# Output projection of the second attention as three rounded products, one step later

## The chip, the cores and the metric

The kernel runs on one core of a Trainium2 chip. The metric is the time of the whole program on the device in microseconds (us), as the median of three runs. All inputs lie in the chip's memory at the start, and the result of shape 32 x 64 x 256 is written back at the end.

## The reference

The program is a two-layer network on `x` of shape (32, 64, 256) with a context `ctx_2048` of the same shape. Each layer is a cross attention and a mixture of experts, each added to `x`. The change lies in the second attention:

```
x = x + xattn1(layernorm(x), ctx)
  q = x @ wq    (16 heads of 128)        k, v = x @ wk, x @ wv    (4 groups of 128)
  k_ctx, v_ctx = ctx @ wk_ctx, ctx @ wv_ctx
  q, k, k_ctx = rms_norm(...);  rope on q and k
  probs = softmax(q @ [k_ctx, k].T / sqrt(128) + causal mask)     (128 keys for each row)
  out   = (probs @ [v_ctx, v]) reshaped to 2048 columns, @ wo     (2048 x 256)
```

The last product, `out @ wo`, is the output projection.

## The kernel before

The 2048 rows of `x` stay in SBUF as 16 tiles of 128 rows (`x_all`). The stages follow each other as blocks in which each engine has an instruction stream written out by hand; an engine issues its stream in order, and semaphores tie the streams together. The stages are: preparing weights, the first attention, the first experts, `between_layers`, `second_attention`, the row statistics, the second experts.

`between_layers` adds the results of the first experts to `x`. GpSimd issues 16 gathers (L1164), and for each tile VectorE adds what came (L1203) and takes the row statistics of the tile before (L1207). In the same block ScalarE and VectorE split the weights of the projections of q, k and v: ScalarE copies a piece of 1024 columns into a rounded format (float32r, L1177), the high part, and VectorE subtracts it from the whole to get the low part (`low`, L1141; one piece is GpSimd's). A product of such values is then made as high x high, high x low and low x high.

`second_attention` runs as a software pipeline of 64 steps, four for each tile (one for each group of four heads), written as `Turns`: each engine has a function `step(i, j)` that issues, for the step u = 8i + j, parts of several steps at once. The class peels the first turn, loops over the middle ones, and then adds the steps after the last, in which only the late parts exist (the drain). Below, a step is named by its number modulo 4. Step kind 0 projects k, kind 1 projects v, kinds 2 and 3 project q; kind 1 has no rope.

In one step TensorE (L1426 to L1444) issues: the scores of four steps back (`score`, L1386 and L1391), the transposes of the probabilities of five steps back (`turn_probs`, L1400), the first half of the projection of this step (`project`, L1365), the products with the values of five steps back (`values`, L1410), a transpose of the rotated rows, the second half of the projection, the output projection of five steps back (`output`, L1421), and the other transpose of rotated rows (`turn_rope`, L1374).

VectorE (L1600 to L1618) issues in one step: the maxima over the scores (`maxima`, L1575), the copy of the transposed probabilities (`copy_probs`, L1587), the reciprocal of the denominators (L1581), both halves of the rotation (`rotate`, L1558 to L1568; the second half waits for the transpose of rotated rows that TensorE issues last in its step), and in some kinds the addition of `ps_y` to `x_all` (`update`, L1592, kind 0) and the statistics (`take_stats`, L1598, kind 1).

ScalarE copies the attention's output from PSUM to `heads` (`keep_heads`, L1506). The wait of `values` for the copied probabilities, and that of the output projection for the heads, read:

```
pe.wait_ge(probsT_ready, u + 1)
pe.wait_ge(heads_ready, u + 1)
```

The weights `o_w` of the output projection are plain float32, and so are the heads. The compiler makes two matmul instructions from each float32 product, so the four products of a step are eight instructions.

Of the kernel before, what the change touches and what calls it, by code (L numbers as in the profile page):

```python
# [7 lines left out]
F32R = mybir.dt.float32r  # L8
# [5 lines left out]
P = 128  # L14
NB = 32
S = 64
# [1085 lines left out]


def between_layers(nc, x_all, stats, mean_var, rstd, results, gather_at, gate, rope, q_norm, k_norm, tables, mask,
                   q_w, kv_w, loaded, q_parts, kv_parts, load_ahead, live):

# [4 lines left out]
    with ExitStack() as ctx:  # L1113
# [13 lines left out]
        steps = s.sem("rope_steps")  # L1127
        masked = s.sem("mask_made")
        high_made = s.sem("weights_high")
        low_made = s.sem("weights_low")  # L1130

        pieces = [[a[:, 1024 * n:1024 * (n + 1)] for a in group]
# [10 lines left out]
        with nc.Block() as block:  # L1143
# [29 lines left out]
            @block.scalar  # L1173
            def _(act):
                act.wait_ge(loaded, SECOND_ATTENTION_LOADED)
                for whole, high, _ in pieces:
                    nc.scalar.copy(high, whole).then_inc(high_made, 1)  # L1177
                act.wait_ge(eps_done, 1)
                nc.scalar.activation(rstd[:], std[:], ACT.Sqrt).then_inc(sqrt_done, 1)

            @block.vector
            def _(dve):
                for n in range(2):
                    low(dve, n)
                dve.wait_ge(angle_loaded, 64)
                half = DH // 2
                link = Chain(dve, steps)
                link(nc.vector.tensor_scalar(w[:, 0, :], w[:, 0, :], float(DH) ** -0.5, None, ALU.mult))
                for n, row in ((0, 0), (1, 2)):
                    nc.vector.tensor_tensor(tables[:, row, 0, :], w[:, n, :], angle[:, 0, :], ALU.mult)  # L1190

                    for a in range(2):
                        o = 1 - a
                        nc.vector.tensor_tensor(tables[:, row, 1, a * half:(a + 1) * half], w[:, n, o * half:(o + 1) * half],
                                                angle[:, 1, a * half:(a + 1) * half], ALU.mult)
                nc.vector.tensor_copy(tables[:, 1, 0, :], w[:, 1, :])
                nc.vector.memset(tables[:, 1, 1, :], 0.0)
                for n in range(2, 8):
                    if n not in POOL_PIECES:
                        low(dve, n)  # L1200
                for t in range(TILES):
                    dve.wait_ge(gathered[t], 16)
                    nc.vector.scalar_tensor_tensor(x_all[:, t, :], results_got[:, t, :], gate[:, t:t + 1], x_all[:, t, :],  # L1203
                                                   ALU.mult, ALU.add).then_inc(added, 1)
                    if t > 0:
                        dve.wait_ge(added, t)
                        nc.vector.bn_stats(stats[:, t - 1, :], x_all[:, t - 1, :]).then_inc(stats_done, 1)  # L1207
                dve.wait_ge(added, TILES)
                nc.vector.bn_stats(stats[:, TILES - 1, :], x_all[:, TILES - 1, :]).then_inc(stats_done, 1)
                for t in range(TILES):  # L1210
                    dve.wait_ge(stats_done, t + 1)
                    nc.vector.bn_aggr(mean_var[:, t, :], stats[:, t, :]).then_inc(var_done, 1)
                dve.wait_ge(var_done, TILES)
                nc.vector.tensor_scalar(std[:], mean_var[:, :, 1], LN_EPS, None, ALU.add).then_inc(eps_done, 1)
                dve.wait_ge(sqrt_done, 1)
                nc.vector.reciprocal(rstd[:], rstd[:])


def second_attention(nc, ctx_in, rows, ctx_loaded, x_all, stats, mean_var, rstd, ident, q_parts, kv_parts, q_w, kv_w, o_w, tables, mask):

    with ExitStack() as ctx:
# [20 lines left out]
        rden = s.sb("a_rden", [P, 2, 4])  # L1244
        probs = s.sb("a_probs", [P, 2, 4, KEYS])
        probs_T = s.sb("a_probs_T", [P, 2, 4, P])
        heads = s.sb("a_heads", [P, 2, HG, 2, S])
        ps_p = [s.ps(f"a_ps_p{n}", [P, 512]) for n in range(2)]
        ps_r = s.ps("a_ps_r", [P, 512])
        ps_s = s.ps("a_ps_s", [P, 4, KEYS])  # L1250
# [26 lines left out]
        probs_turned = s.sem("a_probs_turned")  # L1277
        probsT_ready = s.sem("a_probsT_ready")
        pv_done = s.sem("a_pv_done")
        heads_ready = s.sem("a_heads_ready")  # L1280
        out_done = s.sem("a_out_done")
        x_updated = s.sem("a_x_updated")
# [14 lines left out]
        with nc.Block() as block:  # L1297
# [40 lines left out]
            def _(pe):  # L1338
# [76 lines left out]
                def output(i, j):  # L1415
                    u, g = BODY1 * i + j, j % GROUPS
                    pe.wait_ge(heads_ready, u + 1)
                    if g == 0:
                        wait(pe, x_updated, 2 * i + j // GROUPS)
                    for h in range(HG):  # L1420
                        last = nc.tensor.matmul(ps_y[:, 0:D], heads[:, j % 2, h].rearrange("p b s -> p (b s)"),  # L1421
                                                o_w[:, HG * g + h, :], start=(g == 0 and h == 0),
                                                stop=(g == GROUPS - 1 and h == HG - 1))
                    last.then_inc(out_done, 1)

                def step(i, j):  # L1426
# [11 lines left out]
                        turn_rows(i, j + 1)  # L1438
                    if exists(i, j):
                        project(i, j, 1)  # L1440
                    if exists(i, j - 5):
                        output(i, j - 5)
                    if exists(i, j - 1) and not is_v(j - 1):
                        turn_rope(i, j - 1, 1)  # L1444

# [5 lines left out]
            def _(act):  # L1451
# [50 lines left out]
                def keep_heads(i, j):  # L1502
                    u, m = BODY1 * i + j, j % 2
                    act.wait_ge(pv_done, u + 1)
                    wait(act, out_done, u - 1)
                    nc.scalar.copy(heads[:, m].rearrange("p h b s -> p b h s"), ps_o[:]).then_inc(heads_ready, 1)  # L1506

                def step(i, j):
                    if exists(i, j - 4):
# [30 lines left out]
            def _(dve):  # L1540
# [42 lines left out]
                def copy_probs(i, j):  # L1583
# [2 lines left out]
                    wait(dve, pv_done, u - 1)  # L1586
                    nc.vector.tensor_copy(probs_T[:, m], ps_pT[:]).then_inc(probsT_ready, 1)  # L1587

                def update(i, j):
                    t = 2 * i + j // GROUPS  # L1590
                    dve.wait_ge(out_done, BODY1 * i + j + 1)
# [8 lines left out]
                def step(i, j):  # L1600
# [11 lines left out]
                        part_rows(i, j + 1)  # L1612
                    if exists(i, j) and not is_v(j):
                        rotate(i, j, 1)
                    if (j - 5) % GROUPS == GROUPS - 1 and exists(i, j - 5):
                        update(i, j - 5)
                    if (j - 6) % GROUPS == GROUPS - 1 and exists(i, j - 6):
                        take_stats(i, j - 6)  # L1618

                normalise_rows(0, 0)  # L1620
                part_rows(0, 0)
# [316 lines left out]
def build(nc, a, out):  # L1938
# [3 lines left out]
    with ExitStack() as ctx:  # L1942
# [67 lines left out]
        with ExitStack() as attention:  # L2010
# [2 lines left out]
            mask = t.sb("mask", [P, 4, S], mybir.dt.bfloat16)  # L2013
            q_parts = [t.sb(f"q_{n}", [P, 2, H1 * DH], F32R) for n in ("high", "low")]
            kv_parts = [t.sb(f"kv_{n}", [P, 4, 2, GROUPS * DH], F32R) for n in ("high", "low")]
            rows = t.sb("a_rows", [P, 2, 2, D])
            ctx_loaded = [t.sem(f"a_ctx_loaded{k}") for k in range(2)]

            def load_second_context(sp):
                for k in range(2):  # L2020
# [1 line left out]
                                 ).then_inc(ctx_loaded[k], 16)  # L2022

            between_layers(nc, x_all, stats, mean_var, rstd, results, gather_at, gate, a["rope"], a["L1_xattn_q_norm_w"],
                           a["L1_xattn_k_norm_w"], tables, mask, q_w, kv_w, second_loaded, q_parts, kv_parts,
                           load_second_context, (second_loaded, *ctx_loaded))
            late.close()
            second_attention(nc, a["ctx_2048"], rows, ctx_loaded, x_all, stats, mean_var, rstd, ident, q_parts, kv_parts,
                             q_w, kv_w, o_w, tables, mask)

        w_gu = [w[:, 0:E * 2 * HID1].rearrange("p (e f) -> p e f", e=E)
                for w in (q_w[:].rearrange("p k n -> p (k n)"), kv_w[:].rearrange("p w k n -> p (w k n)"))]
# [30 lines left out]
```

## Time and profile before

| | |
|---|---|
| time, median of three runs | 1495.88 us (1494.94 to 1497.01) |
| the profiled execution's own time | 1499.85 us |
| its span | 1498.1 us |
| TensorE busy | 1360.9 us, 91% |
| VectorE busy | 889.1 us, 59% |
| ScalarE busy | 887.0 us, 59% |
| GpSimd busy | 640.1 us, 43% |
| output projection (L1421) | 512 matmuls, 122.9 us busy |

The span is the time from the first to the last instruction that the profiler recorded. Busy is the union of an engine's instructions; matmuls are pipelined, so the time that a matmul is shown with is longer than the distance from its start to the start of the next. The profile names tiles by the program's names: `a_ps_y` is the PSUM tile of the output projection, `a_ps_o` that of the products with the values, `a_ps_s` that of the scores, `a_ps_pT` that of the transposed probabilities.

### The profile page before, as it was taken

What the parts mean: (1) busy time and instruction counts of PE and PEld (TensorE: products, weight loads), DVE (VectorE), ACT (ScalarE), POOL (GpSimd) and SP (SyncE); (2) the same over time, 40 slices, a digit from 0 to 9 for tenths busy, and PEclk for the clock granted to TensorE, in tenths of its full rate; (3) what the DMA queues carried; (4) which work ended last, traced back from release to release, by engine and by line L of the source; (5) the groups of instructions that cost most, each with busy time, mean ns of one, the idle gap of its engine ahead of it and who ended that gap; (6) DMA issues with size and microseconds to landing.
All of it is one profiled execution on the core that took longest, in us unless ns stands there. A gap on an engine that the chain in (4) does not pass through costs nothing. (4 is left out here: it accounts for less than half of the span.)

```text
span 1498.1 us, 30655 instructions
## 1 busy us (share of the span) xinstructions
PE 1360.9 (91%) x9436; PEld 1123.5 (75%) x9436; DVE 889.1 (59%) x1819; ACT 887.0 (59%) x2894; POOL 640.1 (43%) x521
## 2 busy tenths in 40 slices
PE   4999999999999869893599999999999985799998
PEld 3766667766667669672478888888888865799998
DVE  5777777777777556225565666656665533544444
ACT  3888888888888433233366666666666643433332
POOL 1565556555656250004465565646565531400000
PEclk9999999999999859996799999999999996899999
DMA  7400000000000213112000000000000003000000
GB/s 245 146 16 19 11 11 20 12 11 11 21 11 2 84 47 122 36 60 74 22 4 5 4 7 4 4 4 4 7 4 1 1 1 116 4 11 11 11 11 11
DMA packets 41131, 44.90 MB, mean 30 GB/s; under 512 B 4368, under 2 KB 38647, under 8 KB 40816
## 3 DMA queue, kind: packets, MB, share of 16 engines
q1 hardware_dynamic: 39536, 40.04, 8.6%
q0 software_dynamic: 1536, 4.13, 0.9%
q8 instruction: 31, 0.51, 0.1%
q14 instruction: 28, 0.23, 0.0%
HBM read 35.83 MB, written 8.39 MB: 30 GB/s over the span
## 5 line engine op out<-in xcount | busy, mean ns | idle before, releaser
L328 POOL TENSOR_TENSOR probs<-probs,rden 128x1024 f32<-128x1024 f32 x128 | 242.6, 1895 | 194.1 <-DVE rden L552 194.0
L472 ACT ACTIVATE probs<-ps_s,neg_max 128x256 f32<-128x256 f32 x512 | 237.4, 487 | 3.0 <-DVE neg_max L539 2.4
L1315 POOL TENSOR_TENSOR a_cos<-a_cos,a_sin 128x512 f32<-128x512 f32 x96 | 124.5, 1297 | 96.0 <-DVE a_sin L1568 96.0
L539 DVE TENSOR_REDUCE neg_max<-ps_s 128x4 f32<-128x1024 f32 x128 | 155.6, 1215 | 3.9 <-PE ps_s L379 2.7
L392 PE MATMUL ps_pT<-ident,probs 128*128 128x128 f32 x1024 | 140.3, 280 | 7.7 <-DVE o_w L546 7.7
L1498 ACT ACTIVATE a_probs<-a_ps_s,a_neg_max 128x128 f32<-128x128 f32 x256 | 90.7, 366 | 82.2 <-DVE a_neg_max L1575 82.2
L405 PE MATMUL ps_o<-o_w,ctx_T 128*64 128x256 f32 x1024 | 138.8, 392 | 0.6 <-ACT heads L487 0.6
L392 PEld LDWEIGHTS ps_pT<-ident,probs 128*128 128x128 f32 x1024 | 110.5, 141 | 26.6 <-issue 11.8
L379 PE MATMUL ps_s<-ctx_split,q_split 64*128 64x256 f32 x1536 | 127.7, 299 | 2.2 <-ACT probs L472 2.2
L1421 PE MATMUL a_ps_y<-o_w,a_heads 128*128 128x256 f32 x512 | 122.9, 383 | 2.9 <-ACT a_heads L1506 2.9
L379 PEld LDWEIGHTS ps_s<-ctx_split,q_split 64*128 64x128 f32 x1536 | 101.0, 189 | 20.5 <-issue 4.2
L1325 POOL TENSOR_TENSOR a_probs<-a_probs,a_rden 128x512 f32<-128x512 f32 x64 | 66.6, 1040 | 116.3 <-DVE a_rden L1581 116.2
L1421 PEld LDWEIGHTS a_ps_y<-o_w,a_heads 128*128 128x128 f32 x512 | 97.4, 191 | 20.3 <-ACT a_heads L1506 4.8
L472 ACT ACTIVATION_READ_ACCUMULATOR probs<-ps_s,neg_max 128x1 f32 x512 | 111.2, 217 | 0.0
L1318 POOL TENSOR_TENSOR a_cos<-a_cos,a_inv_rms 128x512 f32<-128x512 f32 x96 | 99.8, 1040 | 7.5
L405 PEld LDWEIGHTS ps_o<-o_w,ctx_T 128*64 128x64 f32 x1024 | 62.2, 136 | 40.5 <-issue 21.1
L1575 DVE TENSOR_REDUCE a_neg_max<-a_ps_s 128x4 f32<-128x512 f32 x64 | 44.0, 688 | 78.7 <-PE a_ps_s L1391 78.6
L532 DVE TENSOR_TENSOR q_split<-ps_q,q_split 128x256 fp32r<-128x256 f32 x128 | 53.9, 421 | 60.8 <-ACT q_split L465 60.3
L1794 PE MATMUL e_ps_h<-gu_high,e_xT_high 128*128 128x352 f32 x256 | 87.4, 341 | 0.9 <-DVE e_xT_low L1882 0.9
L546 DVE COPY o_w<-ps_pT 128x512 f32<-128x512 f32 x128 | 85.7, 669 | 2.9 <-PE ps_pT L392 2.6
L1892 DVE SCALAR_TENSOR_TENSOR e_hid<-e_act_g,combine,e_ps_h 128x176 f32<-128x176 f32 x128 | 50.9, 398 | 57.6 <-ACT e_act_g L1847 49.4
L1558 DVE TENSOR_REDUCE a_mean_sq<-a_square 128x4 f32<-128x512 f32 x96 | 65.8, 685 | 30.4 <-ACT a_square L1469 28.7
(257 smaller groups left out, 3429.2 us busy)
## 6 DMA issues: line engine op xcount, KB each, us to landing
w<-L_ffn_W SPq DMA_DIRECT2D x4, 1408.0 KB, 11.7
ctx_twice<-ctx SPq DMA_DIRECT2D x32, 128.0 KB, 2.7
x_all<-x SPq DMA_DIRECT2D x4, 512.0 KB, 5.8
ctx_tile<-ctx SPq DMA_DIRECT2D x16, 128.0 KB, 2.0
w<-L_ffn_W SPq DMA_DIRECT2D x2, 1024.0 KB, 15.6
expert_rows<-zero SPq DMA_DIRECT2D x16, 128.0 KB, 5.7
o_w<-L_xattn_wo SPq DMA_DIRECT2D x2, 1024.0 KB, 9.9
q_w<-L_xattn_wq SPq DMA_DIRECT2D x1, 2048.0 KB, 7.5
```

The lines of the kernel that those rows point to most:

```text
L328: nc.gpsimd.tensor_tensor(p3, p3, rden[:, j % 4, :].unsqueeze(2).to_broadcast([P, 4, D]), ALU.mult).then_inc(probs_ready, 1)
L379: last = nc.tensor.matmul(ps_s[:, j % 2, 2 * r + qb, :], q_split[own, j % 4, qp, qb * P:(qb + 1) * P], ctx_split[own, k, b, cp, :], start= ...
L392: last = nc.tensor.transpose(ps_pT[:, r, kb, qb * P:(qb + 1) * P], probs[:, j % 4, 2 * r + qb, kb * P:(kb + 1) * P], ident[:])
L405: last = nc.tensor.matmul(ps_o[r * E0:(r + 1) * E0, :], ctx_T[:, k, kb, b * E0:(b + 1) * E0], probs_T[:, j % 2, r, kb, :], start=(kb == 0) ...
L472: last = nc.scalar.activation(probs[:, j % 4, c, :], ps_s[:, j % 2, c, :], ACT.Exp, bias=neg_max[:, j % 4, c:c + 1], scale=1.0, accum_out= ...
L539: nc.vector.tensor_reduce(neg_max[:, j % 4, :], ps_s[:, j % 2], AX.X, ALU.max, negate=True).then_inc(max_ready, 1)
L546: nc.vector.tensor_copy(probs_T[:, j % 2, 1], ps_pT[:, 1]).then_inc(turned_d, 1)
L1315: nc.gpsimd.tensor_tensor(turned_cos[:, n], turned_cos[:, n], turned_sin[:, n], ALU.add).then_inc(summed_up, 1)
L1318: nc.gpsimd.tensor_tensor(turned_cos[:, n], turned_cos[:, n], inv_rms[:, 2 * (j % 2) + n, :].unsqueeze(2).to_broadcast([P, HG, DH]), ALU.m ...
L1421: last = nc.tensor.matmul(ps_y[:, 0:D], heads[:, j % 2, h].rearrange("p b s -> p (b s)"), o_w[:, HG * g + h, :], start=(g == 0 and h == 0) ...
L1498: last = nc.scalar.activation(probs[:, m, a, :], ps_s[:, a, :], ACT.Exp, bias=neg_max[:, m, a:a + 1], scale=1.0, accum_out=den[:, m, a:a + 1])
L1794: last = nc.tensor.matmul(ps_h[j % 4][:, 0:2 * HID1], xT[r][:, k, c, :], gu_parts[w][:, c, j % E, :], start=(m == 0), stop=(m == 5))
```

## The change

The float32r parts `o_parts` of the output weights are made in `between_layers`: ScalarE makes eight copies of 512 columns behind those of the other weights, and VectorE makes eight subtractions of 512 columns, one ahead of each of the additions of the tiles 4 to 11. In `second_attention` the heads are kept as two parts. ScalarE's copy is the high part; the new `part_heads` of VectorE subtracts it from PSUM and gives the low part, and `heads_ready` is now raised by VectorE. Each of the four products of a step becomes three float32r products. On TensorE `output` is issued for six steps back in place of five. On VectorE, `part_heads` stands behind the second half of the rotation in every step, `update` moves one step later (kind 1) and `take_stats` too (kind 2).

```diff
@@ between_layers, ScalarE and VectorE
                 for whole, high, _ in pieces:
                     nc.scalar.copy(high, whole).then_inc(high_made, 1)
+                for n in range(H1 // 2):
+                    nc.scalar.copy(o_parts[0][:, 2 * n:2 * n + 2, :], o_w[:, 2 * n:2 * n + 2, :]).then_inc(out_high, 1)
...
                 for t in range(TILES):
+                    n = t - 4
+                    if 0 <= n < H1 // 2:
+
+                        dve.wait_ge(out_high, n + 1)
+                        nc.vector.tensor_tensor(o_parts[1][:, 2 * n:2 * n + 2, :], o_w[:, 2 * n:2 * n + 2, :],
+                                                o_parts[0][:, 2 * n:2 * n + 2, :], ALU.subtract)
                     dve.wait_ge(gathered[t], 16)
@@ second_attention
-        heads = s.sb("a_heads", [P, 2, HG, 2, S])
+        heads = [s.sb(f"a_heads_{n}", [P, 2, HG, 2, S], F32R) for n in ("high", "low")]
...
-                    for h in range(HG):
-                        last = nc.tensor.matmul(ps_y[:, 0:D], heads[:, j % 2, h].rearrange("p b s -> p (b s)"),
-                                                o_w[:, HG * g + h, :], start=(g == 0 and h == 0),
-                                                stop=(g == GROUPS - 1 and h == HG - 1))
+                    products = [(h, *parts) for h in range(HG) for parts in ((0, 0), (1, 0), (0, 1))]
+                    for m, (h, r, w) in enumerate(products):
+                        last = nc.tensor.matmul(ps_y[:, 0:D], heads[r][:, j % 2, h].rearrange("p b s -> p (b s)"),
+                                                o_parts[w][:, HG * g + h, :], start=(g == 0 and m == 0),
+                                                stop=(g == GROUPS - 1 and m == len(products) - 1))
...
-                    if exists(i, j - 5):
-                        output(i, j - 5)
+                    if exists(i, j - 6):
+                        output(i, j - 6)
...
-                    nc.scalar.copy(heads[:, m].rearrange("p h b s -> p b h s"), ps_o[:]).then_inc(heads_ready, 1)
+                    nc.scalar.copy(heads[0][:, m].rearrange("p h b s -> p b h s"), ps_o[:]).then_inc(heads_high, 1)
...
+                def part_heads(i, j):
+                    u, m = BODY1 * i + j, j % 2
+                    dve.wait_ge(heads_high, u + 1)
+                    wait(dve, out_done, u - 1)
+                    nc.vector.tensor_tensor(heads[1][:, m].rearrange("p h b s -> p b h s"), ps_o[:],
+                                            heads[0][:, m].rearrange("p h b s -> p b h s"), ALU.subtract).then_inc(heads_ready, 1)
...
                     if exists(i, j) and not is_v(j):
                         rotate(i, j, 1)
-                    if (j - 5) % GROUPS == GROUPS - 1 and exists(i, j - 5):
-                        update(i, j - 5)
+                    if exists(i, j - 5):
+                        part_heads(i, j - 5)
                     if (j - 6) % GROUPS == GROUPS - 1 and exists(i, j - 6):
-                        take_stats(i, j - 6)
+                        update(i, j - 6)
+                    if (j - 7) % GROUPS == GROUPS - 1 and exists(i, j - 7):
+                        take_stats(i, j - 7)
```

The rest of the diff passes `o_w` and `o_parts` to the two functions and makes the tiles.

## Rows read from the trace of the kernel before

**Rows 1.** Windows, one tile's period: us; PE, PEld, DVE, ACT, POOL busy; clock; DMA.
```profile
905.00:935.80 30.80, 30.66 (x178) 26.45 (x177) 19.10 (x41) 20.03 (x65) 18.07 (x16) 1.00 0.01 4
```

**Rows 2.** Timeline, a step of kind 1: start us, us, engine, line, operation; idle before.
```profile
907.11 1.06 PE L1386 MATMUL a_ps_s<-kv_w,q_w 128*128 128x128 f32 x8
907.31 0.69 DVE L1566 TENSOR_TENSOR a_cos<-a_ps_p,rope_tables 128x512 f32<-128x512 f32 x1 [0.85 <-PE a_ps_r L1374]
908.58 0.41 DVE L1592 TENSOR_TENSOR x_all<-x_all,a_ps_y 128x256 f32 x1
908.91 0.68 DVE L1575 TENSOR_REDUCE a_neg_max<-a_ps_s 128x4 f32<-128x512 f32 x1
910.24 1.13 PE L1410 MATMUL a_ps_o<-a_probs_T,kv_w 128*128 128x256 f32 x4
912.22 0.59 ACT L1506 COPY a_heads<-a_ps_o 128x512 f32<-128x512 f32 x1
913.04 1.89 PE L1421 MATMUL a_ps_y<-o_w,a_heads 128*128 128x256 f32 x8
914.76 0.60 PE L1374 MATMUL a_ps_r<-ident,a_cos 128*128 128x128 f32 x4
```

**Rows 3.** Timeline, start of the step of kind 3 in the same tile.
```profile
922.02 1.05 PE L1386 MATMUL a_ps_s<-kv_w,q_w 128*128 128x128 f32 x8
...
923.22 0.69 DVE L1575 TENSOR_REDUCE a_neg_max<-a_ps_s 128x4 f32<-128x512 f32 x1
...
924.85 1.02 PE L1410 MATMUL a_ps_o<-a_probs_T,kv_w 128*128 128x256 f32 x4
```

**Rows 4.** Timeline, start of the step of kind 0 that follows.
```profile
930.14 1.06 PE L1386 MATMUL a_ps_s<-kv_w,q_w 128*128 128x128 f32 x8
...
931.61 0.68 DVE L1575 TENSOR_REDUCE a_neg_max<-a_ps_s 128x4 f32<-128x512 f32 x1
...
932.97 1.11 PE L1410 MATMUL a_ps_o<-a_probs_T,kv_w 128*128 128x256 f32 x4
```

**Rows 5.** Groups of instructions, a subtraction of this form: count | busy, mean ns | idle.
```profile
L1550 DVE TENSOR_TENSOR a_rowsT_low<-a_ps_x,a_rowsT_high 128x512 fp32r<-128x512 f32 x16 | 11.1, 692 | 2.9 <-ACT a_rowsT_high L1456 2.1
```

**Rows 6.** Timeline, second experts: first of 33 float32r products of 256 columns, what follows them.
```profile
1401.98 0.28 PE L1817 MATMUL e_ps_y<-e_w_d_high,e_hT_high 128*128 128x256 f32 x1
...
1405.93 0.33 PE L1794 MATMUL e_ps_h<-gu_high,e_xT_high 128*128 128x352 f32 x1
```

**Rows 7.** Timeline of the stage between the layers.
```profile
700.21 2.04 POOL L1164 DMA_INDIRECT results_got<-expert_results,gather_at  x1 [0.30 <-issue]
701.30 3.49 DVE L1141 TENSOR_TENSOR kv_low<-kv_w,kv_high 128x1024 fp32r<-128x1024 f32 x3
...
706.36 1.00 POOL L1164 DMA_INDIRECT results_got<-expert_results,gather_at  x1 [0.30 <-issue]
...
707.27 0.47 DVE L1203 SCALAR_TENSOR_TENSOR x_all<-results_got,gate_f,x_all 128x256 f32<-128x256 f32 x1
...
708.00 0.47 DVE L1203 SCALAR_TENSOR_TENSOR x_all<-results_got,gate_f,x_all 128x256 f32<-128x256 f32 x1
...
717.77 0.48 DVE L1203 SCALAR_TENSOR_TENSOR x_all<-results_got,gate_f,x_all 128x256 f32<-128x256 f32 x1 [0.85 <-DMA results_got<-expert_results,gather_at]
...
722.13 0.43 DVE L1544 TENSOR_SCALAR a_rows<-x_all,mean_var,rstd 128x256 f32<-128x256 f32 x1 [1.11 <-PEq L1143]
```

**Rows 8.** Timeline of the drain.
```profile
1216.78 1.13 PE L1410 MATMUL a_ps_o<-a_probs_T,kv_w 128*128 128x256 f32 x4 [0.95 <-DVE a_probs_T L1587]
...
1218.58 1.99 PE L1421 MATMUL a_ps_y<-o_w,a_heads 128*128 128x256 f32 x8 [0.68 <-ACT a_heads L1506]
...
1220.41 1.05 PE L1386 MATMUL a_ps_s<-kv_w,q_w 128*128 128x128 f32 x8
...
1239.68 0.42 DVE L1592 TENSOR_TENSOR x_all<-x_all,a_ps_y 128x256 f32<-128x256 f32 x1 [3.89 <-PE a_ps_y L1421]
```

**Rows 9.** Windows, the drain's last steps.
```profile
1226.60:1233.80 7.20, 5.58 (x25) 4.34 (x24) 1.47 (x3) 2.09 (x9) 1.04 (x1) 0.82 0.00 1
```

More of the change, by code:

```diff
@@ L1104, in between_layers @@
 def between_layers(nc, x_all, stats, mean_var, rstd, results, gather_at, gate, rope, q_norm, k_norm, tables, mask,
-                   q_w, kv_w, loaded, q_parts, kv_parts, load_ahead, live):
+                   q_w, kv_w, o_w, loaded, q_parts, kv_parts, o_parts, load_ahead, live):
     before = len(SPENT)
@@ L1129, in between_layers @@
         high_made = s.sem("weights_high")
+        out_high = s.sem("output_weights_high")
         low_made = s.sem("weights_low")
@@ L1216, in _, with second_attention @@
                 nc.vector.reciprocal(rstd[:], rstd[:])
-def second_attention(nc, ctx_in, rows, ctx_loaded, x_all, stats, mean_var, rstd, ident, q_parts, kv_parts, q_w, kv_w, o_w, tables, mask):
+def second_attention(nc, ctx_in, rows, ctx_loaded, x_all, stats, mean_var, rstd, ident, q_parts, kv_parts, q_w, kv_w, o_parts, tables, mask):
     with ExitStack() as ctx:
@@ L1279, in second_attention @@
         pv_done = s.sem("a_pv_done")
+        heads_high = s.sem("a_heads_high")
         heads_ready = s.sem("a_heads_ready")
@@ L2015, in build @@
             kv_parts = [t.sb(f"kv_{n}", [P, 4, 2, GROUPS * DH], F32R) for n in ("high", "low")]
+            o_parts = [t.sb(f"o_{n}", [P, H1, D], F32R) for n in ("high", "low")]
             rows = t.sb("a_rows", [P, 2, 2, D])
@@ L2024, in build @@
             between_layers(nc, x_all, stats, mean_var, rstd, results, gather_at, gate, a["rope"], a["L1_xattn_q_norm_w"],
-                           a["L1_xattn_k_norm_w"], tables, mask, q_w, kv_w, second_loaded, q_parts, kv_parts,
+                           a["L1_xattn_k_norm_w"], tables, mask, q_w, kv_w, o_w, second_loaded, q_parts, kv_parts, o_parts,
                            load_second_context, (second_loaded, *ctx_loaded))
@@ L2028, in build @@
             second_attention(nc, a["ctx_2048"], rows, ctx_loaded, x_all, stats, mean_var, rstd, ident, q_parts, kv_parts,
-                             q_w, kv_w, o_w, tables, mask)
+                             q_w, kv_w, o_parts, tables, mask)
         w_gu = [w[:, 0:E * 2 * HID1].rearrange("p (e f) -> p e f", e=E)
```

## The prediction

> **What bounds the kernel now.** I read the windows first, stage by stage. In the second attention a tile takes 30.80 us and TensorE is busy for 30.66 of them at a granted clock of 1.00, which is its 2.4 GHz level [rows 1]; VectorE, ScalarE and GpSimd are busy for 18 to 20 us. So TensorE's stream sets the pace, and time taken out of it comes back, if nothing new stops it. Then I read the timeline of one tile and looked at who is just in time for TensorE, because a stage at 99.5% has no reserve if another engine is late. That place is `values` (L1410), which needs VectorE's copy of the turned probabilities. Call the start of a step's first score matmul S. Where VectorE is in time, `values` starts at S + 2.83 [rows 3, 4]: nothing between them waits. In the step of kind 1 it starts at S + 3.13 (910.24 - 907.11), since VectorE is late there by 0.30 already [rows 2]. The reader is to see why: VectorE's last part of a step can't start before TensorE's last transposes of that step are done (907.31, idle 0.85 before), the update (L1592) follows, and the maxima (L1575), whose copy TensorE needs, stand behind both. From the start of the maxima to `values` it takes 910.24 - 908.91 = 1.33 [rows 2]. So `values` is late as soon as the maxima start after S + 1.50. They start at S + 1.80 in kind 1 [rows 2], S + 1.20 in kind 3 [rows 3] and S + 1.47 in kind 0 [rows 4]; kind 2 has a VectorE that was idle before it. This is the number on which the change is decided.
>
> **The output projection.** Eight matmuls take from 913.04 to 914.76, 1.72 us [rows 2]. Float32r products of 256 columns with a new weight load each take (1405.93 - 1401.98) / 33 = 0.120 us [rows 6]; twelve take 1.44 us. Each output gets 0.28 us shorter. The steps 5 to 63 had 59 outputs, 59 x 1.72 = 101.5; now they have 58 (the first comes in step 6), 58 x 1.44 = 83.5. TensorE's own stream is shorter by 18.0 us up to the drain.
>
> **The subtraction of the heads.** `part_heads` is 512 columns from PSUM and SBUF, as L1550 is: 0.69 us [rows 5]. Instructions of VectorE in a row overlap by 0.08 (one of 0.41 at 908.58, the next at 908.91) [rows 2], so it takes 0.60 from VectorE's stream. It stands behind the second half of the rotation and so ahead of the maxima of the next step, of the copy behind them, and of `values` behind that. Its own input is early (ScalarE's copy starts at 912.22 in a step that ends at 915) [rows 2], and its second wait, for the output of two heads back, is for one issued a step earlier. By kind of the step that follows it:
> - Kind 0: the chain begins at TensorE's transposes and had the maxima at S + 1.47, now S + 2.07; `values` at S + 3.40 in place of 2.83. A group that had to wait is itself longer by up to 0.11 (1.13 against 1.02) [rows 2, 3], of which most was paid before (1.11) [rows 4]. I take 0.60. Steps 8 to 60: 14 x 0.60 = 8.4.
> - Kind 1: the update (0.33, from 908.58 to 908.91) leaves this place and 0.60 comes: + 0.27 [rows 2]. Steps 9 to 61: 14 x 0.27 = 3.8.
> - Kind 2: before it VectorE has idle time in the step without rotation. The moved update waits there for the output, which ends ahead of the next scores: 0.
> - Kind 3: the steps of kind 2 have a chain of exponentials, squares, rotation on ScalarE and VectorE that starts with the maxima and not with TensorE's end. It ends at 923.22 where the maxima start without idle time, S + 1.20 [rows 3]. Now S comes 0.28 earlier (the shorter output of that step), the subtraction puts in 0.60 and the moved statistics about 0.33 (an instruction of 256 columns): 1.20 + 0.28 + 0.60 + 0.33 = S + 2.41. `values` is late by 2.41 - 1.50 = 0.91, and its group by 0.1 more. 14 x 1.00, and 0.68 for step 7, which has no statistics yet: 14.7.
>
> The sum of the new waits is 26.9 us. Each lies on TensorE's stream. Neither delay runs on into the next kind: in kind 3 VectorE has idle time before the last part of the rotation (0.85 at the same place in [rows 2]), and it loses only 1.21 - 0.91 = 0.3 against TensorE. GpSimd's rope is needed a step later. Up to the drain: 26.9 - 18.0 = + 8.9 us.
>
> **The drain.** Without projections TensorE waits in each step for ScalarE's copy of the heads: `values` at 1216.78, output at 1218.58, next scores at 1220.41, 3.63 in all [rows 8]. With the output one step late it follows at once: 0.97 + 1.44 = 2.41, so 1.22 less in steps 65 and 66, and some 0.3 less in step 64: - 2.7. A step there is 1.20 + 1.33 + 3.63 = 6.16 (scores to maxima to `values` to scores), so step 67 begins at 1226.6, and from there to the last update it took 13.1 us, in part at a lower clock (granted 0.82) [rows 8, 9]. Now: step 67 takes 2.53 + 2.41 = 4.94, and the last `values` starts 1.4 after that and ends 1.2 later; then copy 0.6, subtraction 0.7, and twelve products with their tail 1.7: 10.6 at 2.4 GHz. If half of these matmuls run at 1.2 GHz it is 12.2. I take 11.5, - 1.6. Together - 4.3, and between - 2.5 and - 5.3.
>
> **Between the layers.** ScalarE's eight copies lie in time in which it has nothing else to do until the square root at the end. Three subtractions of 1024 columns take 3.49 [rows 7], 1.13 apart, so one of 512 takes 0.60, and eight 4.8. From the tile 4 (707.27) to the tile 15 (717.77) VectorE had 10.5 us for eleven tiles of 0.73 (707.27 to 708.00), so 2.5 of idle time for gathers [rows 7]: the stream ends 2.3 later. The next block started 1.11 after VectorE's last instruction [rows 7], some 0.8 of it for another engine (GpSimd, which clears semaphores there): between + 1.4 and + 2.3. A gather's issue took 2.04 us while VectorE subtracted from two SBUF tiles, and 1.00 otherwise [rows 7], so the gathers move back with it. I take + 2.0.
>
> The Trainium skill (SBUF — State Buffer, Who interferes with whom) says that a `tensor_tensor` with two inputs in SBUF holds off GpSimd's reads but, by inference, not the making of descriptors. By that the gathers' issue would not move and this term would be + 1.4; the 2.04 us here speak against it.
>
> **Sum.** 8.9 - 4.3 + 2.0 = + 6.6 us. The terms come from an execution of 1499.85 us with a span of 1498.1; the median of the runs is 4 us less, and I put the change on top of the median: 1495.9 + 6.6 = 1502.5.
>
> **The rivals.**
> - *Faster, the cover holds.* The place is the maxima behind `part_heads`, the point S + 1.50. If VectorE gets there in time (say, because the subtraction starts while it now waits for the transposes), only TensorE's stream counts: - 18.0 - 4.3 + 2.0 = - 20.3, 1475.6. For it speaks that VectorE is busy only 19.10 of 30.80 [rows 1]; against it that it is issued behind the rotation and that two of the four kinds sit at or over the point already [rows 2, 4]. 12%.
> - *No change.* If the subtraction takes 0.45 of VectorE's stream instead of 0.60, 43 late steps lose 0.15 less each, 6.5 us, and the sum is 0: 1496. The nearest row says 0.60; the share of the statistics and the drain's clock can do part of it. 18%.
> - *Clearly worse.* The subtraction takes its whole 0.69 and the statistics 0.43, and the lateness of kind 3 runs on into kind 0: 43 x 0.09 + 14 x 0.1 + 14 x 0.2 = + 8 more, 1510. 8%.
> - *The products aren't cheap.* Did a float32r product here take what a float32 instruction takes (1.72 / 8 = 0.215), an output would take 2.58 and the kernel 64 x 0.86 = 55 us more, 1558. Rows 6 show the same form at 0.120. 1%.
>
> **How the numbers follow.** 61% for the forecast, whose own range is 1499 to 1507. What can be told from no change is 0.2%, 3.0 us. Slower by more: the forecast, nearly whole, and the last two rivals, 0.67. Within: the second rival with the low edge of the forecast, 0.19. Faster: 0.14. The range 1494 to 1509 leaves out the first rival and the far ends.
>
> **What would show it.** In the profile after, outputs of twelve matmuls from start to next start in 1.44 us; a tile of 31.5 us and not 29.7; TensorE's waits for the copy of the turned probabilities up from a few tenths to 0.6 in kinds 0 and 1 and 0.9 in kind 3, and none in kind 2; scores to scores 4.94 us in the drain; the second attention's first instruction 2 us later. A tile period under 30.7 would make the prediction wrong, and the maxima's start after S would say why.

## The result

The changed kernel takes 1504.87 us (median of 5, 1502.58 to 1505.96), the kernel before, run beside it on the same chip, 1497.01 us (1494.94 to 1498.2). The ratio is 1.0051, with a 95% interval of 1.0036 to 1.0065: 0.5% slower, 7.9 us (5.4 to 9.7). The forecast was 6.6 us more. The profiled execution has a span of 1503.9 us, 5.8 more than before.

First the page: busy time of each engine, share of the span, instructions.

```profile
span 1503.9 us, 31309 instructions
...
PE 1344.1 (89%) x9692; PEld 1117.8 (74%) x9692; DVE 933.0 (62%) x1891; ACT 889.1 (59%) x2902; POOL 641.6 (43%) x521
```

TensorE has 16.8 us less to do (1360.9 before) and the span grew all the same. So TensorE must stand still somewhere it did not before. The window of one tile's work, to be laid beside [rows 1]:

```profile
905.00:936.40 31.40, 29.67 (x193) 25.95 (x192) 21.54 (x45) 20.00 (x65) 18.14 (x17) 1.00 0.02 4
```

Before, TensorE was busy for 30.66 of 30.80 us; now for 29.67 of 31.40. TensorE's idle time went from 0.14 us to 1.73 us. The same instruction (L1604) starts at 912.76 and, two tiles later, at 975.64, so a tile's period is 31.44.

The list of waits (engine, instruction and what it waited for: us in total, times, longest) for the second attention, 760 to 1250 us, says for what:

```profile
PEld a_ps_o L1420 <- DVE a_probs_T L1598: 42.3, 42, 2.0
...
PE a_ps_o L1420 <- DVE a_probs_T L1598: 28.5, 48, 1.8
```

The matmuls' own line was 4.0 us in 4 waits before, that of the weight loads (PEld) 15.1 us in 26. It is `values` (now L1420) waiting for VectorE's copy of the turned probabilities (L1598), the place that the prediction named. The timeline shows the lateness, kind by kind (start us, us, engine, line, operation; in brackets the idle time before it). Kind 1, for [rows 2]:

```profile
909.47 0.28 PE L1432 MATMUL a_ps_y<-o_high,a_heads_high 128*128 128x256 f32 x1
...
910.85 0.60 PE L1384 MATMUL a_ps_r<-ident,a_cos 128*128 128x128 f32 x4
...
911.28 1.06 PE L1396 MATMUL a_ps_s<-kv_w,q_w 128*128 128x128 f32 x8
...
911.49 0.69 DVE L1577 TENSOR_TENSOR a_cos<-a_ps_p,rope_tables 128x512 f32<-128x512 f32 x1 [0.50 <-PE a_ps_r L1384]
...
912.76 0.68 DVE L1604 TENSOR_TENSOR a_heads_low<-a_ps_o,a_heads_high 128x512 fp32r<-128x512 f32 x1
...
913.36 0.68 DVE L1586 TENSOR_REDUCE a_neg_max<-a_ps_s 128x4 f32<-128x512 f32 x1
...
914.69 1.13 PE L1420 MATMUL a_ps_o<-a_probs_T,kv_w 128*128 128x256 f32 x4 [0.39 <-DVE a_probs_T L1598]
```

The subtraction (L1604) stands between the last part of the rotation (L1577 and two more) and the maxima (L1586). It takes 0.60 of VectorE's stream, 912.76 to 913.36. The maxima start at S + 2.08 (913.36 - 911.28) and not at S + 1.80, `values` at S + 3.41 and not S + 3.13. An output of twelve matmuls takes 909.47 to 910.85, 1.38 us.

Kinds 2, 3 and 0 of the same tile, for [rows 3] and [rows 4]:

```profile
919.29 1.06 PE L1396 MATMUL a_ps_s<-kv_w,q_w 128*128 128x128 f32 x8
...
922.13 1.02 PE L1420 MATMUL a_ps_o<-a_probs_T,kv_w 128*128 128x256 f32 x4
...
925.80 1.06 PE L1396 MATMUL a_ps_s<-kv_w,q_w 128*128 128x128 f32 x8
...
927.28 0.68 DVE L1604 TENSOR_TENSOR a_heads_low<-a_ps_o,a_heads_high 128x512 fp32r<-128x512 f32 x1
...
927.88 0.42 DVE L1616 BATCH_NORM_STATS2 stats<-x_all  x1
...
928.22 0.67 DVE L1586 TENSOR_REDUCE a_neg_max<-a_ps_s 128x4 f32<-128x512 f32 x1
...
929.54 1.13 PE L1420 MATMUL a_ps_o<-a_probs_T,kv_w 128*128 128x256 f32 x4 [0.74 <-DVE a_probs_T L1598]
...
934.58 1.06 PE L1396 MATMUL a_ps_s<-kv_w,q_w 128*128 128x128 f32 x8
...
936.65 0.68 DVE L1586 TENSOR_REDUCE a_neg_max<-a_ps_s 128x4 f32<-128x512 f32 x1
...
937.98 1.13 PE L1420 MATMUL a_ps_o<-a_probs_T,kv_w 128*128 128x256 f32 x4 [0.41 <-DVE a_probs_T L1598]
```

Kind 2 has no wait (S + 2.84). In kind 3 subtraction and statistics together push the maxima from S + 1.20 to S + 2.42, and `values` from S + 2.83 to S + 3.74. In kind 0 it is S + 2.07 and S + 3.40.

The drain and the end of the attention, for [rows 8]:

```profile
1228.07 1.05 PE L1396 MATMUL a_ps_s<-kv_w,q_w 128*128 128x128 f32 x8
...
1232.99 1.06 PE L1396 MATMUL a_ps_s<-kv_w,q_w 128*128 128x128 f32 x8
...
1243.50 0.42 DVE L1610 TENSOR_TENSOR x_all<-x_all,a_ps_y 128x256 f32<-128x256 f32 x1 [1.74 <-PE a_ps_y L1432]
```

A step takes 4.92 us there, scores to scores. The second attention, from its first `a_rows` to the last update, takes 517.55 us before (722.13 to 1239.68) and 518.28 after (725.22 to 1243.50).

The stage between the layers, for [rows 7]. The first line is of before, the first instruction of the stage on GpSimd; the others are of after:

```profile
689.97 0.31 POOL L1155 MEMSET mask<- 128x256 bf16 x1 [125.17 <-POOLq L873]
```
```profile
689.76 0.31 POOL L1156 MEMSET mask<- 128x256 bf16 x1 [125.33 <-POOLq L873]
...
701.42 1.96 POOL L1165 DMA_INDIRECT results_got<-expert_results,gather_at  x1 [0.31 <-issue]
...
711.77 1.02 POOL L1165 DMA_INDIRECT results_got<-expert_results,gather_at  x1 [0.30 <-issue]
...
717.65 2.34 POOL L1142 TENSOR_TENSOR kv_low<-kv_w,kv_high 128x1024 fp32r<-128x1024 f32 x1 [2.21 <-DMA results_got<-expert_results,gather_at]
...
717.87 2.40 DVE L1212 SCALAR_TENSOR_TENSOR x_all<-results_got,gate_f,x_all 128x256 f32<-128x256 f32 x1
...
725.22 0.43 DVE L1555 TENSOR_SCALAR a_rows<-x_all,mean_var,rstd 128x256 f32<-128x256 f32 x1 [0.31 <-PEq L1144]
```

The next block starts 3.09 us later, and the stage itself, from these first instructions on, takes 35.46 us for 32.16, 3.3 more. Beside the new subtractions the gathers' issue takes 1.02 us (the first of them 1.34); what is new is an addition (L1212) that takes 2.40 us where its like took 0.47 [rows 7], beside GpSimd's subtraction (L1142).

### The profile page after: what moved, and what is told of

It is laid out like the page before. It is cut to its first block and busy times, and to the rows that moved or that the text cites. A ratio compares the mean times of both kernels' runs of the same rounds, so it can differ in the third digit from the quotient of the medians.

```text
span 1503.9 us, 31309 instructions
## 1 busy us (share of the span) xinstructions
PE 1344.1 (89%) x9692; PEld 1117.8 (74%) x9692; DVE 933.0 (62%) x1891; ACT 889.1 (59%) x2902; POOL 641.6 (43%) x521
## 5 line engine op out<-in xcount | busy, mean ns | idle before, releaser
L1325 POOL TENSOR_TENSOR a_cos<-a_cos,a_sin 128x512 f32<-128x512 f32 x96 | 125.1, 1303 | 87.0 <-DVE a_sin L1579 87.0
L392 PEld LDWEIGHTS ps_pT<-ident,probs 128*128 128x128 f32 x1024 | 110.5, 141 | 26.9 <-issue 12.0
L1420 PE MATMUL a_ps_o<-a_probs_T,kv_w 128*128 128x256 f32 x256 | 70.6, 398 | 29.5 <-DVE a_probs_T L1598 29.5
L1420 PEld LDWEIGHTS a_ps_o<-a_probs_T,kv_w 128*128 128x128 f32 x256 | 44.5, 189 | 54.4 <-DVE a_probs_T L1598 43.7
L1814 PE MATMUL e_ps_h<-gu_high,e_xT_low 128*128 128x352 f32 x256 | 83.6, 327 | 0.0
```

Of the source, the lines that this page charges most:

```text
L392: last = nc.tensor.transpose(ps_pT[:, r, kb, qb * P:(qb + 1) * P], probs[:, j % 4, 2 * r + qb, kb * P:(kb + 1) * P], ident[:])
L1325: nc.gpsimd.tensor_tensor(turned_cos[:, n], turned_cos[:, n], turned_sin[:, n], ALU.add).then_inc(summed_up, 1)
L1420: last = nc.tensor.matmul(ps_o[:, b].rearrange("p h s -> p (h s)"), v[:, k, b, g * DH:(g + 1) * DH], probs_T[:, j % 2, 2 * b:2 * b + 2, :] ...
L1814: last = nc.tensor.matmul(ps_h[j % 4][:, 0:2 * HID1], xT[r][:, k, c, :], gu_parts[w][:, c, j % E, :], start=(m == 0), stop=(m == 5))
```

## The experiments

Each was timed in five rounds against the kernel before (differences from the changed kernel are from its 1504.87), whose medians were 1497.04 (beside the first four) and 1497.29 us (beside the last four). The differences from the changed kernel are a little too large: in each of the six kernels made from it, the median gains 1.9 to 3.4 us more than the stage between the layers and the attention together do in the profiles. So part of the 1504.87, a median of five runs, lies outside both, and where the lengths of stages are given they are the better size. The theory: the subtraction's place in VectorE's stream makes the maxima late in three kinds of four, and this eats what the cheaper products free. The rivals: the products, the later output, or the stage ahead of the attention cost the time.

**The subtraction of the heads taken away**, the twelve products kept.

```diff
                     for m, (h, r, w) in enumerate(products):
-                        last = nc.tensor.matmul(ps_y[:, 0:D], heads[r][:, j % 2, h]...,
+                        last = nc.tensor.matmul(ps_y[:, 0:D], heads[0][:, j % 2, h]...,
...
-                    nc.scalar.copy(heads[0]..., ps_o[:]).then_inc(heads_high, 1)
+                    nc.scalar.copy(heads[0]..., ps_o[:]).then_inc(heads_ready, 1)
...
-                    if exists(i, j - 5):
-                        part_heads(i, j - 5)
```

The kernel leaves out the low part of the heads; the products that read it take the high part a second time, so its result is not the program's, and it serves for the time alone.

> The changed kernel without the subtraction of the heads on VectorE: ScalarE's copy raises heads_ready and all twelve products take the high part, so the low part of the heads is left out. Theory (the subtraction is issued ahead of the next maxima and makes the values late): maxima at S + 1.47 in kinds 0 and 1 and S + 1.81 in kind 3, a tile of 29.5 us in place of 31.4, the kernel 28 us under the changed one, 20 under the one before. Rival (the products or the later output cost what was lost, or VectorE's place does not matter): the time of the changed kernel, within 3 us.

Measured: 1476.57 us, ratio 0.9861 (0.9846 to 0.9876). The attention takes 491.8 us (726.11 to 1217.89), 26.5 less than after the change, with the same matmuls (9692 on the page of both). One tile, its window:

```profile
896.26:925.95 29.69, 29.54 (x195) 26.00 (x193) 19.10 (x40) 20.03 (x65) 18.13 (x17) 1.00 0.02 4
```

TensorE is busy for 29.54 of 29.69 us: it sets the pace again. In kind 1 the maxima are at S + 1.47 and `values` at S + 2.84, in time:

```profile
903.83 1.06 PE L1396 MATMUL a_ps_s<-kv_w,q_w 128*128 128x128 f32 x8
...
905.30 0.68 DVE L1586 TENSOR_REDUCE a_neg_max<-a_ps_s 128x4 f32<-128x512 f32 x1
...
906.67 1.09 PE L1420 MATMUL a_ps_o<-a_probs_T,kv_w 128*128 128x256 f32 x4
```

So 64 subtractions on an engine that is 62% busy cost 28 us, and the rest of the change is a gain of 20 us against the kernel before. That is the size of the first rival (1475.6), with the maxima in time in three kinds; in kind 3 they are still at S + 1.82, by the moved statistics.

**The same subtraction at another place**, between the two halves of the rotation, where VectorE waits for TensorE's transposes.

```diff
                     if exists(i, j) and not is_v(j):
                         rotate(i, j, 0)
+                    if exists(i, j - 5):
+                        part_heads(i, j - 5)
                     if j % GROUPS == 2 and exists(i, j + 2):
                         normalise_rows(i, j + 2)
...
                         rotate(i, j, 1)
-                    if exists(i, j - 5):
-                        part_heads(i, j - 5)
```

> The changed kernel with the subtraction of the heads issued between the two halves of the rotation, where VectorE has 0.5 to 0.85 us of idle time in kinds 0 and 3. Theory (it is the place and not the work): maxima back at S + 1.47 in kinds 0 and 1, still S + 2.42 in kind 3, whose chain has no idle time, a tile of 30.1 us, 18 us under the changed kernel. Rival (VectorE's additional work costs wherever it stands): no gain over the changed kernel.

Measured: 1493.26 us, 0.9975 (0.9966 to 0.9984), 11.6 less than after the change, where 18 were expected. Kinds 0 and 1 did as expected: the maxima are back at S + 1.47 in both. Kind 3 got later. Its timeline:

```profile
922.62 0.68 DVE L1604 TENSOR_TENSOR a_heads_low<-a_ps_o,a_heads_high 128x512 fp32r<-128x512 f32 x1
922.78 1.28 POOL L1325 TENSOR_TENSOR a_cos<-a_cos,a_sin 128x512 f32<-128x512 f32 x1 [1.21 <-DVE a_sin L1579]
...
923.22 1.00 DVE L1555 TENSOR_SCALAR a_rows<-x_all,mean_var,rstd 128x256 f32 x1
923.31 1.06 PE L1396 MATMUL a_ps_s<-kv_w,q_w 128*128 128x128 f32 x8
...
926.32 0.67 DVE L1586 TENSOR_REDUCE a_neg_max<-a_ps_s 128x4 f32<-128x512 f32 x1
...
927.64 1.13 PE L1420 MATMUL a_ps_o<-a_probs_T,kv_w 128*128 128x256 f32 x4 [1.34 <-DVE a_probs_T L1598]
```

`normalise_rows` (L1555) takes 1.00 us here. In the changed kernel it starts ahead of GpSimd's L1325 and takes 0.40:

```profile
925.11 0.40 DVE L1555 TENSOR_SCALAR a_rows<-x_all,mean_var,rstd 128x256 f32 x1
925.27 1.38 POOL L1325 TENSOR_TENSOR a_cos<-a_cos,a_sin 128x512 f32<-128x512 f32 x1 [1.21 <-DVE a_sin L1579]
```

The subtraction ahead of it put it behind GpSimd's start, and the maxima of kind 3 went to S + 3.01 from S + 2.42. Fourteen steps of 0.59 are 8.3 us. By the medians 6.4 are missing of the 18; in the attention, which takes 509.3 us, 8.9 less than after the change, 9.1 are. The Trainium skill (SBUF — State Buffer, Who interferes with whom) says that VectorE in a mode with two ports, which `tensor_scalar` can enter, and GpSimd shut each other out for a whole instruction, and that issue order decides who waits; both timelines agree with the order (1.00 behind, 0.40 ahead). That the instruction ran in such a mode no run shows: in the changed kernel the next one starts 0.32 us behind it, as behind a `TENSOR_TENSOR` of 256 columns (0.33).

**The statistics taken directly behind the update**, in kind 1's stream and not in kind 3's.

```diff
-                    if (j - 7) % GROUPS == GROUPS - 1 and exists(i, j - 7):
-                        take_stats(i, j - 7)
+                    if (j - 6) % GROUPS == GROUPS - 1 and exists(i, j - 6):
+                        take_stats(i, j - 6)
```

> The changed kernel with the row statistics directly behind the update, in kind 1, where VectorE waits. Theory: the maxima of kind 3 go from S + 2.42 to S + 2.09, 14 times 0.33, so 4.6 us under the changed kernel. Rival (the statistics are hidden): no difference.

Measured: 1497.38 us, 1.0004 (0.9995 to 1.0013). The median is 7.5 less than after the change; the attention itself takes 513.9 us (723.45 to 1237.36) against 518.28, 4.4 less, which is the 0.33 of each kind-3 step as expected. In that profile the attention also begins 1.8 us sooner, because the stage between the layers began 2.0 sooner (687.72) with no edit ahead of it; over all profiles that beginning lies between 686.97 and 690.56. So the median confirms the sign, and the stage's length the size.

**The later output alone**: the kernel before, with its float32 products one step later.

```diff
-                    if exists(i, j - 5):
-                        output(i, j - 5)
+                    if exists(i, j - 6):
+                        output(i, j - 6)
...
-                    if (j - 5) % GROUPS == GROUPS - 1 and exists(i, j - 5):
-                        update(i, j - 5)
                     if (j - 6) % GROUPS == GROUPS - 1 and exists(i, j - 6):
-                        take_stats(i, j - 6)
+                        update(i, j - 6)
+                    if (j - 7) % GROUPS == GROUPS - 1 and exists(i, j - 7):
+                        take_stats(i, j - 7)
```

> The kernel before with nothing but the output projection, the update and the statistics one step later; float32 products, no parts. Theory: the step alone helps: kind 1 loses its 0.3 of lateness (4 us in all), step 5 has no output and the drain no longer waits for the heads (6 us): 10 us under the kernel before. Rival (the later step itself is what costs): slower than the kernel before.

Measured: 1489.12 us, 0.9952 (0.9939 to 0.9966), 7.9 less than before where 10 were expected, and the attention takes 508.8 us for 517.55. Of these 8.7, 1.7 are a lower clock at the end of the attention in the profile of before (see the drain, below), so the step is worth about 7. Its kind 3:

```profile
917.25 1.05 PE L1386 MATMUL a_ps_s<-kv_w,q_w 128*128 128x128 f32 x8
...
918.77 0.67 DVE L1575 TENSOR_REDUCE a_neg_max<-a_ps_s 128x4 f32<-128x512 f32 x1
...
920.09 1.13 PE L1410 MATMUL a_ps_o<-a_probs_T,kv_w 128*128 128x256 f32 x4
```

The moved statistics put the maxima at S + 1.52, and `values` at S + 2.84, just in time. That confirms the point S + 1.50 from its other side: 0.33 fits, and 0.60 more does not. The step later is a gain by itself. It takes the update away from ahead of kind 1's maxima and shortens the drain; the change as made spends it.

**The weights' parts alone**: the kernel before with `o_w` split between the layers, unused.

```diff
+                for n in range(H1 // 2):
+                    nc.scalar.copy(o_parts[0][:, 2 * n:2 * n + 2, :], o_w[:, 2 * n:2 * n + 2, :]).then_inc(out_high, 1)
...
                 for t in range(TILES):
+                    n = t - 4
+                    if 0 <= n < H1 // 2:
+                        dve.wait_ge(out_high, n + 1)
+                        nc.vector.tensor_tensor(o_parts[1][...], o_w[...], o_parts[0][...], ALU.subtract)
```

> The kernel before with only the parts of the output weights made between the layers (ScalarE's eight copies, VectorE's eight subtractions), which nothing reads. Theory: the second attention begins 3 us later as in the changed kernel, because VectorE's stream is longer by 4.8 us less 2.5 of idle time, and one addition is held up by GpSimd's subtraction: 1500, 3 over the kernel before. Rival (this stage is hidden by the gathers): no difference.

Measured: 1500.74 us, 1.0027 (1.0018 to 1.0036), 3.5 more than before; the stage takes 35.7 us for 32.16, the same 3.5. The long addition is there as well (2.42 us, behind a GpSimd subtraction of 2.34 that began 0.20 earlier), so it comes with the eight subtractions between the layers and with nothing in the attention.

**The other subtractions of that stage earlier**: in the changed kernel, three pieces of 1024 columns go ahead of the rope tables.

```diff
-                for n in range(2):
+                for n in range(5):
                     low(dve, n)
...
-                for n in range(2, 8):
+                for n in range(5, 8):
                     if n not in POOL_PIECES:
                         low(dve, n)
```

> The changed kernel with three more of VectorE's subtractions of the q and k weights issued ahead of its wait for the rope tables' inputs, in which it is idle for 4.1 us. Theory: VectorE comes to the gathered tiles 2.3 us earlier, the second attention begins 2 to 3 us earlier, 1502. Rival: the gathers set the end, no difference to the changed kernel.

Measured: 1499.79 us, 1.0014 (1.0005 to 1.0023), 5.1 less than after the change by the medians; the stage takes 32.76 us, 2.7 less, as expected. The stage's end:

```profile
718.29 0.48 DVE L1212 SCALAR_TENSOR_TENSOR x_all<-results_got,gate_f,x_all 128x256 f32<-128x256 f32 x1 [0.61 <-DMA results_got<-expert_results,gather_at]
718.52 2.46 POOL L1142 TENSOR_TENSOR kv_low<-kv_w,kv_high 128x1024 fp32r<-128x1024 f32 x1 [2.24 <-DMA results_got<-expert_results,gather_at]
...
722.65 0.43 DVE L1555 TENSOR_SCALAR a_rows<-x_all,mean_var,rstd 128x256 f32<-128x256 f32 x1 [1.11 <-PEq L1144]
```

VectorE waits for gathers again (0.61), its last addition begins ahead of GpSimd's subtraction and takes 0.48, and the stage is 0.6 us longer than that of before. The other 2.7 of its 3.3 had been VectorE's lateness and the collision that followed from it.

**All three placements together**: subtraction between the rotations, but behind `normalise_rows`; statistics behind the update; weights earlier.

```diff
                     if j % GROUPS == 2 and exists(i, j + 2):
                         normalise_rows(i, j + 2)
+                    if exists(i, j - 5):
+                        part_heads(i, j - 5)
...
```

The rest of this edit is that of the second, third and sixth experiments; the last experiment has it too.

> The changed kernel with the subtraction of the heads between the halves of the rotation but behind the normalisation of the next rows (which GpSimd held up for 0.6 us in each tile when the subtraction stood ahead of it), the statistics behind the update, and the weights' subtractions earlier. Theory: maxima at S + 1.47, S + 1.47, S + 1.20 and S + 2.09 in kinds 0 to 3, a tile of 29.8 us, 1479. Rival (VectorE's work in kind 2 stalls on something else): a tile over 30.1.

Measured: 1477.39 us, 0.9872 (0.9856 to 0.9887). With every subtraction in place it is 27.5 us less than after the change. Maxima stand at S + 1.47 in kinds 0 and 1, at S + 1.20 in kind 2 and, in kind 3, at S + 2.10 (916.28 - 914.18):

```profile
914.18 1.06 PE L1396 MATMUL a_ps_s<-kv_w,q_w 128*128 128x128 f32 x8
...
916.28 0.68 DVE L1586 TENSOR_REDUCE a_neg_max<-a_ps_s 128x4 f32<-128x512 f32 x1
```

It is only 0.8 us over the first experiment, but that does not make the subtractions nearly free: the first has neither of the other two placements, so its stage between the layers is 3.1 us longer, and its attention still has the statistics ahead of kind 3's maxima. The attention takes 496.65 us here and 491.78 there. With the statistics moved there too it would be some 487.3 (an estimate: 14 x 0.32 less), so here the subtractions cost about 9 us, nearly all in kind 3 (14 x 0.60 = 8.4).

**The rows one step sooner as well.** `normalise_rows` and the subtraction both lie in the step of kind 2, ahead of kind 3's maxima; the first moves into the step before.

```diff
-                    if j % GROUPS == 2 and exists(i, j + 2):
-                        normalise_rows(i, j + 2)
+                    if exists(i, j - 5):
+                        part_heads(i, j - 5)
+                    if j % GROUPS == 1 and exists(i, j + 3):
+                        normalise_rows(i, j + 3)
```

> As the kernel of the moved subtraction, statistics and weights, and the normalisation of the next tile's rows goes from kind 2 to kind 1, where VectorE waits. Theory: the maxima of kind 3 at S + 1.76, a tile of 29.45 us, 5 us less again, 1474. Rival (another engine than VectorE is late in kind 3 by then): no further gain.

Measured: 1472.71 us, 0.9836 (0.9822 to 0.985), the fastest of all: 24.6 less than before and 32 less than after the change.

```profile
911.36 1.06 PE L1396 MATMUL a_ps_s<-kv_w,q_w 128*128 128x128 f32 x8
...
913.12 0.68 DVE L1586 TENSOR_REDUCE a_neg_max<-a_ps_s 128x4 f32<-128x512 f32 x1
```

Kind 3's maxima are at S + 1.76, 0.34 sooner than in the last one, which is `normalise_rows`' share. They are still 0.26 over the point. The attention takes 492.2 us, some 5 over the same estimate of 487.3.

## Why the prediction was right, and where its terms were off

The mechanism and the number held; five terms, each by its own step.

- *The new waits*, 26.9 us. Forecast for maxima and `values`: S + 2.07 and S + 3.40 in kind 0, 0.27 more in kind 1, none in kind 2, S + 2.41 and 0.91 late in kind 3. Measured: S + 2.07 and 3.40; + 0.28; none; S + 2.42 and 0.91. With the subtraction away the attention is 26.5 us shorter, which the terms give too: 26.9, less 14 x 0.32 for kind 3, where `values` stay late (at S + 3.15) by the statistics, and 14 x 0.29 more for kind 1, which is now in time (S + 2.84) where it was late before, 26.5.
- *TensorE's stream*, 18.0 us less. The products are cheaper than [rows 6] made them: 1.37 or 1.38 us in most outputs of kinds 0, 1 and 3, 1.41 in the others and in all of kind 2. At a mean of 1.39 it is 59 x 1.72 - 58 x 1.39 = 20.9 us. Waits less stream are then 26.9 - 20.9 = + 6.0; from the scores of step 6 to those of step 64 it is 7.41 more (446.62 to 454.03), and 1.31 less ahead of that: + 6.1. The forecast was + 8.9. This is the largest term mis-sized.
- *The drain*, forecast - 4.3, measured - 5.37 (from the scores of step 64 to the last update, 32.33 to 26.96). The steps take 4.92 for 4.94; the rest is in the last stretch, from the scores of step 67 on, forecast 11.5 and measured 10.51 for 13.09. Not all of that is the change's. The 13.09 of the profile of before had a lower clock, and the kernel with the weights' parts alone, whose code is that of before here, takes 11.41 at the full one. The two windows:

```profile
1226.59:1239.68 13.09, 9.97 (x42) 7.26 (x40) 2.16 (x5) 2.68 (x10) 1.04 (x1) 0.87 0.00 1
```
```profile
1228.92:1240.33 11.41, 8.29 (x42) 6.07 (x40) 2.16 (x5) 2.68 (x10) 1.04 (x1) 1.00 0.00 0
```

  At one clock the drain is 3.7 us shorter, not 5.4. The prediction took the 13.1 as the price of that stretch, and it was the price of one execution.
- *Between the layers*, forecast + 2.0, measured + 3.3 in the stage's own length, and 3.5 (2.7 to 5.4) by the weights alone. The reason that I gave was wrong. I had the gathers' issue slowed by VectorE's subtractions, from the 2.04 of [rows 7], and it stayed at 1.02 beside subtractions of 512 columns (but for one of 1.34). Instead VectorE, busy to the end, met GpSimd's subtraction and stood for 1.9 us (2.40 - 0.47). Its last addition is 4.2 us later (721.97 for 717.77), these 1.9 and the 2.3 that the prediction had; 1.1 of it is absorbed behind it, mostly in the wait ahead of the next block (1.11 before, 0.31 after). The Trainium skill (SBUF — State Buffer, Who interferes with whom) says that VectorE with two inputs in SBUF contends with a GpSimd instruction that reads SBUF, and, by inference, that a `tensor_tensor` does not hold off the making of descriptors. The traces agree with the first (2.40 for 0.47). With the second they agree beside most subtractions of 512 columns (1.02) and not beside those of 1024: there the issue takes 2.04 and 1.96 before and 1.96 and 1.97 after, and where three of these were moved ahead of the rope tables, long issues came with them (1.92 and 1.95, at 693.54 and 695.77).
- *What the prediction did not have.* From the last update to the end of the span it is 258.4 us before and 260.4 after. Of the 2.0, 1.5 are the last 33 products of the second experts, 5.71 us and not 4.23; the other 0.5 is no more than the eight experiments differ by between the last update and these products (251.5 to 252.4 us). The windows of these products, before and after:

```profile
1491.32:1495.55 4.23, 4.22 (x33) 4.01 (x33) 0.00 (x0) 0.00 (x0) 0.00 (x0) 1.00 0.00 0
```
```profile
1495.63:1501.34 5.71, 5.70 (x33) 5.49 (x33) 0.00 (x0) 0.00 (x0) 0.00 (x0) 0.70 0.00 0
```

The granted clock is 1.00 in one and 0.70 in the other. Of the eight experiments one other (the statistics behind the update) shows 5.72 there and seven 4.22 or 4.23, with no edit in that stage in any. What decides it stays open; it is not the change's doing in a way that I can show.

So the profile's sum is + 0.7 (attention: 6.1 - 5.4) + 3.1 + 2.0 = + 5.8 us, and the forecast was + 6.6. With both stretches of lower clock at the full one (1.7 less for before, 1.5 less for after) it is + 6.0. Against the forecast, the products came out 2.8 us better (+ 6.1 for + 8.9), the drain at one clock 0.6 worse (- 3.7 for - 4.3), the stage ahead 1.3 worse and the tail, which it did not have, 0.5; the stages ahead of both, with no edit, took 0.2 less. The agreement is in part that of errors that cancel. The medians say + 7.9, with an interval of 5.4 to 9.7; the 2 us over the profiles' sum stay open.

The rivals: *the cover holds* failed for this placement, by the maxima at S + 2.07 where S + 1.50 decides, and the first, seventh and eighth experiments reach its time (1475.6) or come near it once that point is kept in three kinds. *No change* would have needed a subtraction of 0.45; it is 0.60. *Clearly worse* needed lateness to run on into the next kind, and kind 0 had just its own 0.60. *The products aren't cheap* fell with the 1.38.

## What to carry to other kernels

When work moves from the bounding engine to an idle one, price it by its place in that engine's stream and not by its length: the same 64 subtractions cost 28 us (26.5 in the attention's length) ahead of an instruction for which the bounding engine waits. Where their engine waits anyway (ahead of the maxima of kinds 0 and 1) the better place makes them free, and where it has no idle time (kind 3) each still costs its 0.60. For each kind of step, find the point at which the other engine becomes late and how far each instruction stands from it; then place the new one in the idle time, and look what it pushes against. Before a large change is dropped for a small loss, run it with its added work taken away; that says how much a better place can give back. And before two totals are compared, compare the stages, each from its own first instruction, and their clocks with those of another run of the same code: here 1.7 us of the drain's gain was the clock of one execution.

## What the runs showed of the hardware

- Twelve float32r products of 256 columns took 1.37 or 1.38 us (0.115 each) in most outputs of kinds 0, 1 and 3, and 1.41 (0.118) in the others and in every one of kind 2, at a granted clock of 1.00; [rows 6] have 0.120. Waits ahead of them are not the cause: without the subtraction, where TensorE stands idle for 0.15 us in a tile, both figures are there again, with the same mean of 1.39. The cause stays open.
- The granted clock fell in single stretches of some executions and not in others of the same code: 0.87 in the last 13.09 us of the attention before, where the weights' parts alone had 1.00 and 11.41 us, and 0.70 in the last products after, 5.71 us for 4.23.
- In collisions of VectorE and GpSimd the later one lost most of what was left of the other: an addition of 256 columns with two inputs in SBUF took 2.40 us and not 0.47 when it began 0.22 us behind GpSimd's subtraction, a `TENSOR_SCALAR` took 1.00 and not 0.40 when it began 0.44 behind GpSimd's sum, and the one that went first lost little: GpSimd's sum took 1.38 with L1555 started 0.16 ahead of it, and 1.28 where VectorE's L1604, with one input in PSUM, was.
